# Feed-forward selection products over 128 rows filled with zeros, in place of 74, 42 and 10

## The chip, the cores and the metric

The program runs on one core of one Trainium2 chip. The metric is device time in microseconds (us) of one execution, lower is better. The kernel before took 1863.45 us, the median of three executions from 1862.88 to 1869.68 us.

## The reference

Four residual layers over x of 1024 tokens by 512 features: attention, a feed-forward with 4-bit weights, a second attention, and a mixture of low-rank experts. The change touches the feed-forward alone, which rebuilds its weights from packed integers:

```python
def _dequant(qw, qz, sc, g_idx):
    """W[i,j] = sc[g[i],j] * (wq[i,j] - (zq[g[i],j] + 1))."""
    ...
    return sc[g_idx] * (wq - zq[g_idx])
w_gu = _dequant(qweight_gu, qzeros_gu, scales_gu, g_idx_gu)          # 512 x 2752, 4 groups
inter = jnp.einsum('bsh,hf->bsf', x, w_gu)
gate, up = (inter[..., :INTER], inter[..., INTER:])                  # INTER = 1376
h = jax.nn.silu(gate) * up
w_d = _dequant(qweight_down, qzeros_down, scales_down, g_idx_down)   # 1376 x 512, 10 groups
return jnp.einsum('bsf,fh->bsh', h, w_d)
```

Each row i of a weight belongs to a group g[i], which is data. So each row needs the scale and the zero point of its group.

## The kernel before

**Engines and order.** Each stage is a block in which every engine (TensorE, VectorE, ScalarE, GpSimd, and SyncE, which issues the transfers) has its own instruction list written out by hand; semaphores tie them together. A stage begins for an engine when all have ended the one before.

**Selection.** The rows of scales and zero points are picked by a product with a one-hot matrix: `hot_*` has a 1 where row i belongs to group g, `sel_*` holds the tables. A scale is kept as two parts (a rounded one and the rest) whose sum is the full value. On the partitions (rows of the array) of one tile lie: the scale's high part at rows 0 to 9, its low part at rows 32 to 41, the zero points at rows 64 to 73. A scale is selected by a product that contracts over rows 0 to 41 (42 rows), a zero point for gate and up by one over rows 0 to 73 (74 rows, of which `zero_gu` is zero in rows 0 to 63), and a zero point for down by one over rows 64 to 73 (10 rows).

**Stage s1** (`finish_layer0`, L1594 on) ends the first attention: it projects its output, adds and normalises it, block of 128 tokens by block, in a seam of VectorE, ScalarE, TensorE and GpSimd steps (`Seam`). In between it builds the one-hot tables, and selects and rebuilds the three weight chunks of the first feed-forward tile (`select_first`, `first_weights`). GpSimd clears the tables ahead of it (L1671 to L1674); ScalarE's copy of the scales (L1711) and a transfer of SyncE wait for `sel_zero`.

**Stage f0** (`swiglu`) walks over 11 tiles of 128 features (the last has 96). The eight middle bodies run in a hardware loop of pairs. In the body of tile f TensorE does, in this order:

```
    for h in range(2):
        select(f + 1, 1 - par, h, F_next)       # 4 products of 256 columns
        wait w_lo, hid, added(f*8 + 4h + 2)
        24 products of 512 columns              # gate and up of tile f, tokens half h
        if h == 0: down(f - 1, 1 - par, 1, P)   # 12 products of 512 columns
    select(f + 1, 1 - par, 2, F_next)           # 2 products of 512 columns
    down(f, par, 0, F)                          # 12 products of 512 columns
```

Chunks 0 and 1 are two row blocks each of the gate and up weights, chunk 2 is the down weight. A chunk's select is four products (zero point, scale, zero point, scale, L2098 and L2099) or two (L2089 and L2090). VectorE then computes `diff` = nibble minus zero point (L2038) and `weight` = diff times scale (L2043), ScalarE rounds the weight (`high`, L1988), GpSimd takes the rest (`low`, L1960). All other products are in three parts by the helper `products` (L392), a high and a low part of both sides.

**What TensorE may have to wait for.** `select` of the next chunk waits for `weight_done`, as VectorE reads the banks that it writes. The gate and up products of half 0 write into `core.slots[0]`, in which `down` left the sums of token blocks 0 and 1 (`dn_bank`), so they wait until VectorE has added those two to `acc` (L2054, semaphore `added`); half 1 waits the same way for blocks 4 and 5. VectorE's list in the body: unpack the next nibbles, weights chunk 0, `hid` of half 0 (L2049, waits for ScalarE's `gate`), adds of blocks 4 to 7 of the tile before, weights chunk 1, `hid` of half 1, weights chunk 2, adds of blocks 0 to 3. ScalarE also copies the one-hot columns of the next down tile, 80 rows of them, into `hot_tile` (L1983).

Of the kernel before, what the change touches and what calls it, by code (L numbers as in the profile page):

```python
# [13 lines left out]
F32 = mybir.dt.float32  # L14
# [7 lines left out]
P = 128  # L22
# [1570 lines left out]
def finish_layer0(core, consts, xh, xl, ctxn, wo_h, wo_l, x_src, x_dst, tables, io, zeros_scr):  # L1593
# [4 lines left out]
    with core.stage("s1") as sb:  # L1598
# [32 lines left out]
                   (x_tile[:, :, :], y_tile[:, :, :], spare[:, 0:2 * D].rearrange("p (i d) -> p i d", i=2),  # L1631
                    spare[:, 2 * D:2 * D + Seam.SMALL]), (xh, xl), (core.banks[2], core.banks[3]))
        HOT_BANKS = [(t, min(t + 4, TILES)) for t in range(0, TILES, 4)]
        hot_out = [hot_gu[0:HOT, :]] + [hot_dn[0:HOT, (t0 - KT) * P:(t1 - KT) * P] for t0, t1 in HOT_BANKS[1:]]

        with nc.Block() as block:

            @block.sync
            def _(sp):
                for b in range(2):  # L1640
                    way.load(sp, b)
                sp.wait_ge(zq_set, 1)
                sp.dma_start(zq[0:ZERO_GU, :], io["qzeros_gu"].rearrange("g (i c) -> (g i) c", i=NIBBLES)).then_inc(zq_loaded, 16)
                sp.dma_start(zq[ZERO_GU:ZERO_ROWS, 0:dn_words], io["qzeros_dn"].rearrange("g (i c) -> (g i) c", i=NIBBLES)).then_inc(zq_loaded, 16)
                sp.dma_start(scale_gu, io["scales_gu"]).then_inc(scale_loaded, 16)
                sp.dma_start(scale_dn, io["scales_dn"]).then_inc(scale_loaded, 16)
                sp.dma_start(group[:, :], io["group"]).then_inc(group_loaded, 16)
                sp.dma_start(shift[:, :], io["shift"]).then_inc(group_loaded, 16)
                sp.wait_ge(ids_set, 1)
                sp.dma_start(ids[0:KT, :], io["idx_gu"].rearrange("(f p) -> f p", p=P)).then_inc(ids_loaded, 16)  # L1650
                sp.dma_start(ids[32:32 + FT - 1, :], io["idx_dn"][0:(FT - 1) * P].rearrange("(f p) -> f p", p=P)).then_inc(ids_loaded, 16)
                sp.dma_start(ids[32 + FT - 1:32 + FT, 0:F_LAST],
                             io["idx_dn"][(FT - 1) * P:INTER].rearrange("(a p) -> a p", a=1)).then_inc(ids_loaded, 16)
                for b in range(2, way.RING):
                    way.load(sp, b)
                load_nibbles(sp, io, raw, 0, 0, P, raw_loaded)
                sp.wait_ge(zeros_set, 1)
                sp.dma_start(zeros_scr, zeros[:, :].bitcast(F32)).then_inc(zeros_out, 16)
                sp.wait_ge(zeros_out, 16)
                sp.wait_ge(sel_zero, 3)  # L1660
                sp.dma_start(sel_gu[64:64 + GU_GROUPS, :, :].bitcast(F32).rearrange("g s n -> g (s n)"),
                             zeros_scr[0:ZERO_GU, :].rearrange("(g i) c -> g (i c)", i=NIBBLES)).then_inc(zeros_back, 16)
                sp.dma_start(sel_dn[64:64 + GROUPS, :].bitcast(F32).rearrange("g (i c) -> g i c", i=NIBBLES),
                             zeros_scr[ZERO_GU:ZERO_ROWS, 0:D // NIBBLES].rearrange("(g i) c -> g i c", i=NIBBLES)).then_inc(zeros_back, 16)
                way.sync(sp)

            @block.gpsimd
            def _(pool):
                pool.memset(zq[:, :], 0).then_inc(zq_set, 1)
                pool.memset(ids[:, :], 0).then_inc(ids_set, 1)  # L1670
                pool.memset(hots[:, :, :], 0.0).then_inc(hots_zero, 1)  # L1671
                pool.memset(sel_gu[:, :, :].bitcast(F32), 0.0).then_inc(sel_zero, 1)
                pool.memset(sel_dn[:, :].bitcast(F32), 0.0).then_inc(sel_zero, 1)
                pool.memset(zero_gu[0:64, :].bitcast(F32), 0.0).then_inc(sel_zero, 1)  # L1674
                pool.wait_ge(scale_hi, 1)
                pool.tensor_tensor(sel_dn[32:32 + GROUPS, :], scale_dn, sel_dn[0:GROUPS, :].bitcast(F32),
                                   ALU.subtract).then_inc(scale_lo, 1)
                pool.wait_ge(scale_hi, 2)
                pool.wait_ge(scale_lo, 1)
                pool.tensor_tensor(sel_gu[32:32 + GU_GROUPS, :, :].rearrange("g s n -> g (s n)"), scale_gu,  # L1680
                                   sel_gu[0:GU_GROUPS, :, :].bitcast(F32).rearrange("g s n -> g (s n)"), ALU.subtract).then_inc(scale_lo, 1)
                pool.wait_ge(scale_lo, 2)

                def low_weight(c):
                    pool.wait_ge(w_hi, c + 1)
                    pool.tensor_tensor(chunk_parts[c][1], like(weight[:, c % 2, :], c), chunk_parts[c][0].bitcast(F32),
                                       ALU.subtract).then_inc(w_lo, 1)

                for b in range(4):
                    way.gpsimd(pool, b)  # L1690
                pool.wait_ge(at_turned, 2 * KT)
                pool.memset(ctxn[:, :, :], 0.0).then_inc(acc_zero, 1)
                for b in range(4, TB):
                    way.gpsimd(pool, b)
                    if b > 4:
                        low_weight(b - 5)
                pool.wait_ge(acc_zero, 1)
                pool.wait_ge(w_lo, 3)

            @block.scalar  # L1700
            def _(act):
# [5 lines left out]
                for n in range(KT):  # L1707
                    high(n)
                act.wait_ge(scale_loaded, 32)
                act.wait_ge(sel_zero, 3)  # L1710
                act.activation(sel_dn[0:GROUPS, :], scale_dn, ACT.Copy).then_inc(scale_hi, 1)  # L1711
                for n in range(KT, 2 * KT):
                    high(n)
# [1 line left out]
                for s in range(Seam.STEPS):  # L1715
                    way.scalar(act, s)
                    if 1 <= s < 1 + len(HOT_BANKS):
                        i = s - 1
                        act.wait_ge(hots_turned, i + 1)
                        t0, t1 = HOT_BANKS[i]  # L1720
                        act.activation(hot_out[i], at_banks[i][0:HOT, 0:(t1 - t0) * P], ACT.Copy).then_inc(hot_copied, 1)
                        if i == 0:
                            act.activation(zero_gu[64:HOT, :], at_banks[0][64:HOT, :], ACT.Copy).then_inc(hot_copied, 1)
                    if s in (6, 7, 8):
# [82 lines left out]
            def _(pe):  # L1807
# [8 lines left out]
                def select_first(c):  # L1816
# [8 lines left out]
                    else:  # L1825
                        for i in range(2):
                            k = 2 * c + i
                            zo, so = (t[:, i * 2 * P:(i + 1) * 2 * P].rearrange("p (s n) -> p s n", s=2) for t in (zero, scale))
                            pe.matmul(zo, zero_gu[0:64 + GROUPS, k * P:(k + 1) * P], sel_gu[0:64 + GROUPS, :, 0:P], start=True, stop=True)
                            mm = pe.matmul(so, hot_gu[0:32 + GROUPS, k * P:(k + 1) * P], sel_gu[0:32 + GROUPS, :, 0:P], start=True, stop=True)  # L1830
                    mm.then_inc(selected, 1)

                def project(b):
# [28 lines left out]
def swiglu(core, consts, acc, xh, xl, tables, io, x_src, x_dst, ahead):  # L1862
# [9 lines left out]
    G, GD, WIDE = GU_GROUPS, DN_GROUPS, 2 * INTER  # L1872
    CHUNKS = 3
    with core.stage("f0") as sb:
        hot_tile = sb("hot_tile", [P, 2, P], F32R)
        hot_gu, zero_gu, hot_dn, sel_gu, sel_dn = (tables[n] for n in ("hot_gu", "zero_gu", "hot_dn", "sel_gu", "sel_dn"))
        shift, raw, nibble = tables["shift"], tables["raw"], tables["nibble"]
        diff = sb("diff", [P, 2, HALF])
# [55 lines left out]
        with nc.Block() as block:  # L1934
# [18 lines left out]
            def _(pool):  # L1953
                pool.sem_inc(S["h_lo"], 2)
                pool.sem_inc(S["w_lo"], CHUNKS)
                def low(f, par, c, F):
                    h, l = parts(par, c, F)
                    pool.wait_ge(S["w_hi"], f * CHUNKS + (c + 1))
# [21 lines left out]
            def _(act):  # L1980
                def hot(f, par, F):
                    act.wait_ge(S["selected"], f * CHUNKS)
                    act.activation(hot_tile[0:80, par, 0:F], hot_dn[0:80, bass.ds(f * P, F)].bitcast(F32), ACT.Copy).then_inc(S["hot_copied"], 1)  # L1983

                def high(f, par, c, F):
                    h, l = parts(par, c, F)
# [15 lines left out]
                    if F_next:  # L2002
                        high(f + 1, 1 - par, 2, F_next)

                act.sem_inc(S["hot_copied"], 1)
                act.sem_inc(S["w_hi"], CHUNKS)
                turns(act, body)
                for s in range(Seam.STEPS):
# [69 lines left out]
            def _(pe):  # L2078
# [3 lines left out]
                def select(f, par, c, F):  # L2082
# [1 line left out]
                    if c or not first_tile(f):  # L2084
                        pe.wait_ge(S["weight_done"], f * CHUNKS + c)
                    if c == 2:
                        pe.wait_ge(S["hot_copied"], f + 1)
                        hot = hot_tile[:, par, 0:F]
                        pe.matmul(zero_bank[0:F, :], hot[64:64 + GD, :], sel_dn[64:64 + GD, :], start=True, stop=True)  # L2089
                        mm = pe.matmul(scale_bank[0:F, :], hot[0:32 + GD, :], sel_dn[0:32 + GD, :], start=True, stop=True)  # L2090
                    else:
                        pe.sem_inc(S["own_pe"], 1)
                        for i in range(2):
                            hot = hot_gu[:, (2 * c + i) * P:(2 * c + i + 1) * P]
                            cols = bass.ds(f * P, F)
                            zo, so = (b[:, i * 2 * P:(i + 1) * 2 * P].rearrange("p (s n) -> p s n", s=2)[:, :, 0:F]
                                      for b in (zero_bank, scale_bank))
                            pe.matmul(zo, zero_gu[0:64 + GD, (2 * c + i) * P:(2 * c + i + 1) * P], sel_gu[0:64 + GD, :, cols], start=True, stop=True)  # L2098
                            mm = pe.matmul(so, hot[0:32 + GD, :], sel_gu[0:32 + GD, :, cols], start=True, stop=True)  # L2099
                    mm.then_inc(S["selected"], 1)  # L2100

                def down(f, par, half, F):
# [455 lines left out]
```

## Time and profile before

| | |
|---|---|
| median of 3 executions | 1863.45 us (1862.88 to 1869.68) |
| profiled execution, its own time | 1863.53 us |
| its span, first to last instruction | 1861.8 us |
| stage s1, about | 377 to 440 us of the span |
| stage f0, about | 440 to 663 us |
| busy over the span | PE 91%, PEld 71%, DVE 57%, ACT 43%, POOL 35% |
| mean granted TensorE clock | 0.957 |

PE is TensorE's products, PEld its weight loads, DVE VectorE, ACT ScalarE, POOL GpSimd. The duration shown for a product runs from its start to its end through a pipeline, so products overlap in the listing: what a product costs TensorE is the distance from its start to the start of the next. A granted clock of 1.0 is 2.4 GHz, of 0.5 is 1.2 GHz.

### The profile page before, as it was taken

What the parts mean: (1) busy time and instruction counts of PE and PEld (TensorE: products, weight loads), DVE (VectorE), ACT (ScalarE), POOL (GpSimd) and SP (SyncE); (2) the same over time, 40 slices, a digit from 0 to 9 for tenths busy, and PEclk for the clock granted to TensorE, in tenths of its full rate; (3) what the DMA queues carried; (4) which work ended last, traced back from release to release, by engine and by line L of the source; (5) the groups of instructions that cost most, each with busy time, mean ns of one, the idle gap of its engine ahead of it and who ended that gap; (6) DMA issues with size and microseconds to landing.
All of it is one profiled execution on the core that took longest, in us unless ns stands there. A gap on an engine that the chain in (4) does not pass through costs nothing. (4 is left out here: it accounts for less than half of the span.)

```text
span 1861.8 us, 28199 instructions
## 1 busy us (share of the span) xinstructions
PE 1689.3 (91%) x8934; PEld 1325.4 (71%) x8934; DVE 1056.8 (57%) x2338; ACT 806.0 (43%) x1791; POOL 648.5 (35%) x634
## 2 busy tenths in 40 slices
PE   4979999967999947999999999999999999999666
PEld 3845555455777725888888888888888888888554
DVE  3476777375555473655645646555455555556463
ACT  3137777743222232533534544444444435344342
POOL 3023212142333222533533542534344426334232
PEclk9979999988999969999999999999999999999878
DMA  3632211022112021000000000010000000000101
GB/s 114 131 68 42 32 26 20 2 86 80 46 39 75 0 68 40 23 7 29 23 6 28 23 6 28 23 34 6 23 28 23 6 28 23 17 0 12 58 24 45
DMA packets 64144, 64.66 MB, mean 35 GB/s; under 512 B 6740, under 2 KB 43346, under 8 KB 64061
## 3 DMA queue, kind: packets, MB, share of 16 engines
q1 hardware_dynamic: 64078, 63.85, 12.9%
q8 instruction: 34, 0.56, 0.1%
q14 instruction: 32, 0.25, 0.0%
HBM read 51.71 MB, written 11.69 MB: 34 GB/s over the span
## 5 line engine op out<-in xcount | busy, mean ns | idle before, releaser
L1190 POOL TENSOR_TENSOR a_probs<-a_probs,a_rinv 128x128 f32<-128x128 f32 (+7 forms) x256 | 285.9, 1149 | 593.9 <-DVE a_rinv L1382 593.9
L1399 DVE TENSOR_TENSOR a_pt_l<-bank,a_pt_h 128x256 fp32r<-128x256 f32 (+1 forms) x448 | 219.8, 498 | 384.3 <-ACT a_pt_h L1301 378.2
L1301 ACT ACTIVATE a_pt_h<-bank 128x256 fp32r<-128x256 f32 (+1 forms) x448 | 199.3, 445 | 533.9 <-PE bank L1539 532.7
L1343 DVE CUSTOM_DVE_ANT_0 a_probs<-slot,mask 128x1024 f32<-128x1024 f32 (+7 forms) x256 | 191.8, 752 | 57.1 <-PE slot L392 53.2
L1539 PE MATMUL bank<-ident,a_probs 128*128 128x128 f32 x1152 | 205.1, 278 | 15.4 <-DVE a_pt_l L1399 8.3
L841 DVE CUSTOM_DVE_ANT_0 a_junk<-slot,mask 128x128 f32<-128x128 f32 (+7 forms) x256 | 181.0, 752 | 58.9 <-PE slot L863 57.6
L1264 ACT ACTIVATE a_probs<-a_probs,a_low 128x1024 f32<-128x1024 f32 (+7 forms) x256 | 197.8, 777 | 19.2 <-DVE a_low L1343 16.0
L825 ACT ACTIVATE a_pt<-bank 128x512 f32<-128x512 f32 (+3 forms) x384 | 161.4, 498 | 56.4 <-PE bank L890 53.8
L1539 PEld LDWEIGHTS bank<-ident,a_probs 128*128 128x128 f32 x1152 | 143.1, 142 | 55.7 <-DVE a_pt_l L1399 23.1
L392 PE MATMUL bank<-a_pt_h,a_vh 128*128 128x256 f32 (+1 forms) x448 | 178.2, 398 | 0.0
L392 PE MATMUL slot<-a_kh,a_qh 128*128 128x512 f32 (+3 forms) x384 | 133.7, 348 | 12.7 <-DVE a_vt L1355 5.5
L392 PE MATMUL bank<-a_pt_h,a_vl 128*128 128x256 f32 (+1 forms) x448 | 143.7, 321 | 0.0
L392 PE MATMUL bank<-a_pt_l,a_vh 128*128 128x256 f32 (+1 forms) x448 | 143.7, 321 | 0.0
L392 PE MATMUL slot<-a_kh,a_ql 128*128 128x512 f32 (+3 forms) x384 | 133.4, 347 | 0.0
L392 PE MATMUL slot<-a_kl,a_qh 128*128 128x512 f32 (+3 forms) x384 | 133.0, 346 | 0.0
L392 PE MATMUL slot<-a_wo_h,a_at_h 128*128 128x512 f32 x256 | 100.9, 394 | 1.5 <-DVE a_at_l L1388 1.5
L392 PE MATMUL slot<-xh,a_wqh 128*128 128x512 f32 x256 | 101.9, 398 | 0.0
L392 PE MATMUL slot<-a_wo_h,a_at_l 128*128 128x512 f32 x256 | 100.3, 392 | 0.0
L392 PE MATMUL slot<-xl,a_wqh 128*128 128x512 f32 x256 | 100.2, 392 | 0.0
L392 PE MATMUL slot<-xh,a_wql 128*128 128x512 f32 x256 | 100.1, 391 | 0.0
L392 PE MATMUL slot<-a_wo_l,a_at_h 128*128 128x512 f32 x256 | 100.0, 390 | 0.0
L793 POOL TENSOR_SCALAR_AFFINE_SELECT a_pt<-a_pt 128x512 f32<-128x512 f32 x64 | 40.8, 637 | 149.6 <-ACT a_pt L825 149.6
(303 smaller groups left out, 3676.5 us busy)
## 6 DMA issues: line engine op xcount, KB each, us to landing
wq_raw<-in_L_attn_w_q SPq DMA_DIRECT2D x32, 256.0 KB, 6.2
a_wo_raw<-in_L_attn_w_o SPq DMA_DIRECT2D x32, 256.0 KB
f_raw<-in_L_ffn_qweight_gu SPq DMA_DIRECT2D x80, 64.0 KB, 2.2
a_q_stack<-q_parts SPq DMA_DIRECT2D x30, 128.0 KB
f_raw<-in_L_ffn_qweight_down SPq DMA_DIRECT2D x10, 256.0 KB, 3.4
q_first<-q_parts SPq DMA_DIRECT2D x18, 128.0 KB, 4.6
acc<-in_L_attn_resid SPq DMA_DIRECT2D x2, 1024.0 KB
q_parts<-p_rh SPq DMA_DIRECT2D x8, 256.0 KB, 3.9
```

The costliest lines, as they stand in the source:

```text
L392: mm = pe.matmul(out, w, m, start=start and n == 0, stop=stop and n == len(pairs) - 1)
L793: pool.affine_select(tile, tile, [[0, GH], [1, P]], ALU.is_ge, 0.0, base=0, channel_multiplier=-1).then_inc(sel_done, 1)
L825: act.activation(pt[n % PT][:, j, 0:w], ring_bank(it)[:, 0:w], ACT.Exp, scale=-1.0).then_inc(ring_free, 1)
L841: dve.tensor_tensor_reduce(junk[:, s_home[n][0] * HALF:s_home[n][0] * HALF + w], score_bank(n, 0, w), mask[:, T - w:T], 1.0, 3e38, ALU.add ...
L1190: pool.tensor_tensor(block_of(u, b), block_of(u, b), rinv[:, u % NB, b:b + 1].to_broadcast([P, width(u, b)]), ALU.mult).then_inc(norm_done, 1)
L1264: act.activation(block_of(u, b), block_of(u, b), ACT.Exp, bias=low[:, i, b:b + 1], scale=-1.0, accum_out=sums[:, i, b:b + 1]).then_inc(exp ...
L1301: act.activation(pt_h[:, n % 4, c:HALF], tbank[n % 2][:, c:HALF], ACT.Copy).then_inc(pt_hi, 1)
L1343: dve.tensor_tensor_reduce(block_of(u, b), slot_of(n)[:, 0:w], mask[:, T - w:T], 1.0, 3e38, ALU.add, ALU.min, low[:, i, b:b + 1]).then_inc ...
L1399: dve.tensor_tensor(pt_l[:, n % 4, c:HALF], tbank[n % 2][:, c:HALF], pt_h[:, n % 4, c:HALF].bitcast(F32), ALU.subtract).then_inc(pt_lo, 1)
L1539: t = pe.transpose(tbank[n % 2][:, b * P:(b + 1) * P], block_of(u, b)[:, kb * P:(kb + 1) * P], ident[:, :])
```

## The change

All selection products contract over all 128 rows; the rows that should not count are zeros on the one-hot side. For this `hot_gu` and `zero_gu` are cleared whole, `hot_gu` then gets rows 0 to 63 only, and the down tile has two one-hot tiles, `hot_tile` (rows 0 to 63) and `zero_tile` (rows 64 to 79), cleared once at the start of f0 by GpSimd and filled by two copies of ScalarE per feature tile in place of one. The number, the order and the columns of TensorE's products stay as they were.

```diff
-        hot_out = [hot_gu[0:HOT, :]] + ...
+        hot_out = [hot_gu[0:64, :]] + ...
...
-                pool.memset(zero_gu[0:64, :].bitcast(F32), 0.0).then_inc(sel_zero, 1)
+                pool.memset(zero_gu[:, :].bitcast(F32), 0.0).then_inc(sel_zero, 1)
+                pool.memset(hot_gu[:, :].bitcast(F32), 0.0).then_inc(sel_zero, 1)
...
-                act.wait_ge(sel_zero, 3)
+                act.wait_ge(sel_zero, 4)
...
-                            pe.matmul(zo, zero_gu[0:64 + GROUPS, k * P:(k + 1) * P], sel_gu[0:64 + GROUPS, :, 0:P], start=True, stop=True)
-                            mm = pe.matmul(so, hot_gu[0:32 + GROUPS, k * P:(k + 1) * P], sel_gu[0:32 + GROUPS, :, 0:P], start=True, stop=True)
+                            pe.matmul(zo, zero_gu[:, k * P:(k + 1) * P], sel_gu[:, :, 0:P], start=True, stop=True)
+                            mm = pe.matmul(so, hot_gu[:, k * P:(k + 1) * P], sel_gu[:, :, 0:P], start=True, stop=True)
...
-        hot_tile = sb("hot_tile", [P, 2, P], F32R)
+        hot_tile, zero_tile = sb("hot_tile", [P, 2, P], F32R), sb("zero_tile", [P, 2, P], F32R)
+        tile_zero = core.sem("f0_tile_zero")
...
+                pool.memset(hot_tile[:, :, :].bitcast(F32), 0.0).then_inc(tile_zero, 1)
+                pool.memset(zero_tile[:, :, :].bitcast(F32), 0.0).then_inc(tile_zero, 1)
...
-                    act.activation(hot_tile[0:80, par, 0:F], hot_dn[0:80, bass.ds(f * P, F)].bitcast(F32), ACT.Copy).then_inc(S["hot_copied"], 1)
+                    cols = bass.ds(f * P, F)
+                    act.activation(hot_tile[0:64, par, 0:F], hot_dn[0:64, cols].bitcast(F32), ACT.Copy).then_inc(S["hot_copied"], 1)
+                    act.activation(zero_tile[64:80, par, 0:F], hot_dn[64:80, cols].bitcast(F32), ACT.Copy).then_inc(S["hot_copied"], 1)
...
+                act.wait_ge(tile_zero, 2)
...
-                        hot = hot_tile[:, par, 0:F]
-                        pe.matmul(zero_bank[0:F, :], hot[64:64 + GD, :], sel_dn[64:64 + GD, :], start=True, stop=True)
-                        mm = pe.matmul(scale_bank[0:F, :], hot[0:32 + GD, :], sel_dn[0:32 + GD, :], start=True, stop=True)
+                        pe.matmul(zero_bank[0:F, :], zero_tile[:, par, 0:F], sel_dn[:, :], start=True, stop=True)
+                        mm = pe.matmul(scale_bank[0:F, :], hot_tile[:, par, 0:F], sel_dn[:, :], start=True, stop=True)
...
-                            pe.matmul(zo, zero_gu[0:64 + GD, (2 * c + i) * P:(2 * c + i + 1) * P], sel_gu[0:64 + GD, :, cols], start=True, stop=True)
-                            mm = pe.matmul(so, hot[0:32 + GD, :], sel_gu[0:32 + GD, :, cols], start=True, stop=True)
+                            pe.matmul(zo, zero_gu[:, rows], sel_gu[:, :, cols], start=True, stop=True)
+                            mm = pe.matmul(so, hot_gu[:, rows], sel_gu[:, :, cols], start=True, stop=True)
```

GpSimd's list at the clearing of the tables in stage s1, with the difference in its rows:

```order
 L1673 MEMSET f_sel_dn 128x512
-L1674 MEMSET f_zero_gu 64x512
-L1676 TENSOR_TENSOR f_sel_dn<-s_pack,f_sel_dn 10x512
-L1680 TENSOR_TENSOR f_sel_gu<-s_pack,f_sel_gu 4x2752
+L1674 MEMSET f_zero_gu 128x512
+L1675 MEMSET f_hot_gu 128x512
+L1677 TENSOR_TENSOR f_sel_dn<-s_pack,f_sel_dn 10x512
+L1681 TENSOR_TENSOR f_sel_gu<-s_pack,f_sel_gu 4x2752
```

One clearing of 512 columns has come in ahead of the two subtractions of the scales; the numbers of the lines below it have moved.

ScalarE's list at the start of stage f0, before:

```order
L1979 UNCONDITIONAL_BRANCH
L1983 ACTIVATE f_hot_tile<-f_hot_dn 80x128
L1988 ACTIVATE f_wh<-f_weight 128x512
L1998 ACT_TABLE_LOAD
L1998 ACTIVATE f_gate<-slot 128x512
```

and with the change:

```order
L1983 UNCONDITIONAL_BRANCH
L1988 ACTIVATE f_hot_tile<-f_hot_dn 64x128
L1989 ACTIVATE f_zero_tile<-f_hot_dn 16x128
L1994 ACTIVATE f_wh<-f_weight 128x512
L2004 ACT_TABLE_LOAD
L2004 ACTIVATE f_gate<-slot 128x512
```

A second small copy stands between the first and the rounding of the weight, here and once in each of the other bodies that have a next tile (ten in all).

## Rows read from the trace of the kernel before

**Rows 1.** The page's part 2: granted clock of TensorE in 40 slices, in tenths.
```profile
PEclk9979999988999969999999999999999999999878
```

**Rows 2.** Busy times by window; columns: us, PE, PEld, DVE, ACT, POOL, clock, DMA, GB/s.
```profile
482.00:502.00 20.00, 20.00 (x83) 15.04 (x82) 11.01 (x18) 4.56 (x8) 6.28 (x6) 1.00 0.15 40
```

**Rows 3.** Waits of PE from 449 to 644 us: total us, times, longest.
```profile
PE bank L2098 <- DVE f_weight L2043: 0.7, 1, 0.7
PE slot L392 <- DVE acc L2054: 0.2, 1, 0.2
```

**Rows 4.** Timeline of PE, 498 to 504 us; start, duration, line, operation, tiles.
```profile
498.06 0.39 PE L392 MATMUL slot<-xh,f_wl 128*128 128x512 f32 x1
498.37 0.49 PE L2089 MATMUL bank<-f_sel_dn,f_hot_tile 10*128 10x512 f32 x1
...
499.56 0.40 PE L392 MATMUL slot<-f_dl,f_hh 128*128 128x512 f32 x1
...
502.12 0.28 PE L2098 MATMUL bank<-f_sel_gu,f_zero_gu 74*128 x1
502.33 0.38 PE L2099 MATMUL bank<-f_sel_gu,f_hot_gu 42*128 x1
...
503.26 0.50 PE L392 MATMUL slot<-xh,f_wh 128*128 128x512 f32 x1
503.60 0.39 PE L392 MATMUL slot<-xl,f_wh 128*128 128x512 f32 x1
```

**Rows 5.** Timeline of PEld (weight loads), 461 to 463 us, with idle before them.
```profile
461.68 0.19 PEld L2098 LDWEIGHTS bank<-f_sel_gu,f_zero_gu 74*128 74x128 f32 x1
462.11 0.18 PEld L2099 LDWEIGHTS bank<-f_sel_gu,f_hot_gu 42*128 42x128 f32 x1 [0.24 <-issue]
```

**Rows 6.** Timeline of PE in the second attention, products of 256 columns.
```profile
903.23 0.28 PE L392 MATMUL bank<-a_pt_l,a_vh 128*128 128x256 f32 x1
...
903.70 0.28 PE L392 MATMUL slot<-a_kh,a_ql 128*128 128x256 f32 x1
```

**Rows 7.** Timeline of PE, last feature tile, down products over 96 rows.
```profile
656.93 0.40 PE L392 MATMUL slot<-f_dh,f_hh 96*128 96x512 f32 x1
657.16 0.40 PE L392 MATMUL slot<-f_dl,f_hh 96*128 96x512 f32 x1
```

**Rows 8.** Timeline of ACT and DVE beside Rows 4.
```profile
498.48 0.60 ACT L1998 ACTIVATE f_gate<-slot 128x512 f32<-128x512 f32 x1 [3.61 <-PE slot L392]
...
501.03 1.28 DVE L2054 TENSOR_TENSOR acc<-acc,slot 128x512 f32<-128x512 f32 x2
...
501.69 0.29 ACT L1983 ACTIVATE f_hot_tile<-f_hot_dn 80x128 fp32r x1
```

**Rows 9.** Timeline, tile 9 to tile 10: DVE's adds and the product after them.
```profile
641.52 1.27 DVE L2054 TENSOR_TENSOR acc<-acc,slot 128x512 f32<-128x512 f32 x2
...
642.94 0.44 PE L392 MATMUL slot<-xh,f_wh 128*96 128x512 f32 x1 [0.22 <-DVE acc L2054]
```

**Rows 10.** Timeline, middle of a body: last product of half 0, adds 4 and 5.
```profile
488.51 0.40 PE L392 MATMUL slot<-xh,f_wl 128*128 128x512 f32 x1
...
490.18 1.28 DVE L2054 TENSOR_TENSOR acc<-acc,slot 128x512 f32<-128x512 f32 x2
```

**Rows 11.** Timeline of DVE in body 0 of f0: the first unpacking, with its wait.
```profile
448.60 1.02 DVE L2022 TENSOR_SCALAR f_nibble<-f_raw,f_shift 128x1536 uint32<-128x1536 uint32 x1 [9.57 <-DMA f_raw<-in_L_ffn_qweight_down]
```

**Rows 12.** Timeline of DVE in stage s1: the first diff, with its wait.
```profile
422.75 0.69 DVE L1787 TENSOR_TENSOR s_pack<-f_nibble,slot 128x512 f32<-128x512 uint32 x1 [0.84 <-PE slot L1830]
```

**Rows 13.** Timeline of POOL and ACT in stage s1: table cleared, scales copied.
```profile
381.78 0.52 POOL L1674 MEMSET f_zero_gu<- 64x512 f32 x1
...
383.15 0.63 ACT L1711 ACTIVATE f_sel_dn<-s_pack 10x512 fp32r<-10x512 f32 x1 [2.21 <-DMA s_pack<-in_L_ffn_scales_down]
```

**Rows 14.** Busy times by window, the starts of f0 and of the second attention.
```profile
440.60:447.10 6.50, 6.41 (x14) 4.62 (x15) 0.00 (x0) 0.01 (x1) 0.00 (x0) 0.50 0.37 95
...
700.20:703.20 3.00, 2.98 (x7) 2.42 (x8) 0.74 (x1) 0.00 (x0) 2.84 (x4) 0.50 0.03 9
```

More of the change, by code:

```diff
@@ L1633, in finish_layer0 @@
         HOT_BANKS = [(t, min(t + 4, TILES)) for t in range(0, TILES, 4)]
-        hot_out = [hot_gu[0:HOT, :]] + [hot_dn[0:HOT, (t0 - KT) * P:(t1 - KT) * P] for t0, t1 in HOT_BANKS[1:]]
+        hot_out = [hot_gu[0:64, :]] + [hot_dn[0:HOT, (t0 - KT) * P:(t1 - KT) * P] for t0, t1 in HOT_BANKS[1:]]
         with nc.Block() as block:
@@ L1659, in _ @@
                 sp.wait_ge(zeros_out, 16)
-                sp.wait_ge(sel_zero, 3)
+                sp.wait_ge(sel_zero, 4)
                 sp.dma_start(sel_gu[64:64 + GU_GROUPS, :, :].bitcast(F32).rearrange("g s n -> g (s n)"),
@@ L1720, in _ @@
                         t0, t1 = HOT_BANKS[i]
-                        act.activation(hot_out[i], at_banks[i][0:HOT, 0:(t1 - t0) * P], ACT.Copy).then_inc(hot_copied, 1)
+                        act.activation(hot_out[i], at_banks[i][0:HOT if i else 64, 0:(t1 - t0) * P], ACT.Copy).then_inc(hot_copied, 1)
                         if i == 0:
@@ L2003, in body @@
                         high(f + 1, 1 - par, 2, F_next)
-                act.sem_inc(S["hot_copied"], 1)
+                act.sem_inc(S["hot_copied"], 2)
+                act.wait_ge(tile_zero, 2)
                 act.sem_inc(S["w_hi"], CHUNKS)
@@ L2086, in select @@
                     if c == 2:
-                        pe.wait_ge(S["hot_copied"], f + 1)
-                        hot = hot_tile[:, par, 0:F]
-                        pe.matmul(zero_bank[0:F, :], hot[64:64 + GD, :], sel_dn[64:64 + GD, :], start=True, stop=True)
-                        mm = pe.matmul(scale_bank[0:F, :], hot[0:32 + GD, :], sel_dn[0:32 + GD, :], start=True, stop=True)
+                        pe.wait_ge(S["hot_copied"], f * 2 + 2)
+                        pe.matmul(zero_bank[0:F, :], zero_tile[:, par, 0:F], sel_dn[:, :], start=True, stop=True)
+                        mm = pe.matmul(scale_bank[0:F, :], hot_tile[:, par, 0:F], sel_dn[:, :], start=True, stop=True)
                     else:
@@ L2093, in select @@
                         for i in range(2):
-                            hot = hot_gu[:, (2 * c + i) * P:(2 * c + i + 1) * P]
+                            rows = slice((2 * c + i) * P, (2 * c + i + 1) * P)
                             cols = bass.ds(f * P, F)
```

## The prediction

> **What bounds the kernel now.** Read the page's row of granted clocks first: TensorE runs near full speed almost everywhere [rows 1], so no large stretch is bought back by the clock alone. Next the busy times by window: in the middle of stage f0, 20 us hold 20.00 us of PE against 11.01 of DVE, 4.56 of ACT and 6.28 of POOL, at clock 1.00 [rows 2]. PE is the bound there. Its waits say the same: over 195 us of the stage it waits twice, 0.7 and 0.2 us [rows 3]. What PE issues in f0 is therefore on the path, until something else is late. That "busy" is not all work, though, which only the distances between starts show.
>
> **What a selection costs now.** Two neighbouring products of 512 columns over all rows start 0.2327 us apart: from 499.56 to 502.12 there are eleven such steps, 2.56 us [rows 4]. Products over 96 rows take the same step, 0.23 us from 656.93 to 657.16 [rows 7], so fewer than 128 rows cost nothing as such. From 498.06 (the last product of gate and up) over the two selections of the down chunk to the second product of `down`, 499.56, are 1.50 us [rows 4]; four plain steps would be 0.93. So 0.57 us are extra, for three changes of the number of rows: 128 to 10, to 42, to 128. From 502.12 over the four selections of a gate and up chunk to the second product after them, 503.60, are 1.48 us [rows 4]. Five products of 256 columns over 128 rows start from 903.23 to 903.70, three of them between the two rows, which is 0.117 a step [rows 6]. Four of these and one of 0.233 would be 0.70, so 0.78 us are extra, for four changes (74 to 42, to 74, to 42, to 128; into 74 rows the steps and loads are like those among 128). Both give about 0.19 us a change. The weight loads show what the time is: the load for 74 rows that comes after products over 128 has no idle ahead of it; that for 42 rows behind it, at 462.11, has 0.24 us [rows 5]. A load does not run under a product whose number of rows differs, except 74 beside 128.
>
> **What goes, part by part.** All selections of f0 behind its first chunk look like this. I go by places.
>
> *Middle of a body* (select chunk 1), ten bodies: 0.78 each, 7.8 us. It stays only if nothing is late next. After it the gate and up products of half 1 wait for the adds of blocks 4 and 5. The last product of half 0 starts at 488.51; PE would be ready for half 1 at 488.51 + 13 x 0.2327 + 4 x 0.117 = 492.00. The two adds end at 490.18 + 1.28 = 491.46 [rows 10]. From the end of an add to the product that it releases are 0.15 us: 641.52 + 1.27 = 642.79 to 642.94 [rows 9]. That is 491.61, 0.39 us early. The gain stands.
>
> *From one body to the next* (select chunk 2, `down` half 0, select chunk 0), nine places: TensorE alone would gain 0.57 + 0.78 = 1.35. But the products of half 0 then wait for the adds of blocks 0 and 1, and these hang on the last product of the tile before through ACT and DVE: it starts at 498.06, ACT's gate at 498.48, then DVE's hid, diff, weight, and the adds at 501.03, which end at 502.31 [rows 8]. None of this chain waits for a selection, so it keeps its length. PE would be ready at 498.06 + 15 x 0.2327 + 4 x 0.117 = 502.02, and is released at 502.31 + 0.15 = 502.46. It waits 0.44 us, which it does not now, as it comes at 503.26 [rows 4]. Starting afresh, its second product follows 0.34 us later (as 503.26 to 503.60), at 502.80, where it stands at 503.60 now. The gain is 0.80, not 1.35: nine times, 7.2 us. DVE's adds become the bound of this part of the body.
>
> *Tile 9 to tile 10:* PE waits for the same adds already [rows 9], there is no selection of chunk 0, and chunk 2 ends sooner for nothing. Gain 0.
>
> *First selection of f0:* what it gains is taken by the wait of 0.7 us in front of chunk 1 of body 0 [rows 3], which grows. That wait ends with VectorE's weights of chunk 0, whose unpacking waited 9.57 us for a transfer, until 448.60 [rows 11]. Gain 0.
>
> *Stage s1:* VectorE is the bound there, and its first diff waits 0.84 us for a selection of four products [rows 12]. Three steps of 0.31 become 0.117, 0.6 us sooner, and the other two selections are not waited for. Bounds 0 and 0.6; I take 0.6, since VectorE runs without a gap for 13 us behind this wait.
>
> **What is added.** In s1, one clearing of 512 columns on POOL, 0.52 us by the one beside it; the tables are then ready at 382.30 + 0.52 = 382.82, and ACT's copy that waits for them starts at 383.15, held by a transfer [rows 13]: 0, and at most 0.5 if the transfer came sooner. At the start of f0, two clearings of 256 columns, some 0.5 us by the same row, hold ACT's list; its next work that matters is at 451. A second copy on ACT per tile, 0.29 us as the first [rows 8], stands at 501.98, and ACT is free until the next gate some 7 us later: 0. What a product over 128 rows costs more than one over 42 is bounded by the 0.117 and 0.2327 steps used above, which are of 128 rows: 0.
>
> **Sum.** 7.8 + 7.2 + 0.6 = 15.6 us. The profiled execution took 1863.53 us, 0.08 over the median of 1863.45, so the forecast is **1847.9 us**.
>
> **The rivals.**
>
> *The adds do not bind* (0.17). If DVE's chain is shorter than the ends in the listing suggest, by the 0.44 us of the wait, each of the nine places gains 1.35 in place of 0.80: 5.0 us more, 1842.9. For it: ends of operations overlap their successors by some 0.1 us. Against it: the wait at tile 9 is there already, with the same chain [rows 9].
>
> *The loads still do not run under the products* (0.08): what costs is a load for a short product, not the change in rows. A load of 0.19 and a product of 0.117 end to end are 0.31, just the step between selections now. Then the gate and up parts keep their time, the two down products lose little, and the time stays, 1863.5. The Trainium skill has a rule that speaks for this ("TensorE: Matmul & The Clock Gate", "What overlaps and what doesn't"): a weight load overlaps with products in flight only where its row group differs, which two products over all 128 rows never offer. Against it stands the second attention: products of 256 columns over 128 rows start 0.117 us apart [rows 6], less than one such load takes [rows 5]. Loads of equal rows do run ahead there.
>
> *Slower: the clock steps down in f0* (0.03). PE gets nine new idle places of 0.44 us. At the two starts, TensorE had stood idle for some 3 us or more and ran at 0.50 for 6.5 and 3.0 us of work [rows 14], at 0.43 us a product in place of 0.233; so each us at the low clock loses 0.46. If half of the 188 us of f0's bodies fell to it, that is 94 x 0.46 = 43 us, 1863.5 - 15.6 + 43 = 1891. It decides from 15.6 / 0.46 = 34 us of low clock on. Against it: idle places of 0.7 and 0.2 us [rows 3] are there already, and the windows around them show full clock.
>
> **Range and chances.** A change within 0.5%, 9.3 us, cannot be told from none. The forecast has 0.62; left is 0.10 for something between it and no change, such as a second wait of 0.4 us in each body. After f0 all moves forward by some 16 us, and the clock rises 3.0 us into the work at one start and 6.5 at another [rows 14]; a start that goes from the one to the other gives or takes 3.5 x 0.46 = 1.6 us, and there are two or three. So the forecast's own range is 1844.5 to 1851.5. With the first rival less one such step the low end is 1841; towards the case in between the high end is 1855. Faster 0.87 (0.62, 0.17 and 0.08 of the case between), the same 0.10, slower 0.03.
>
> **What would show each step.** In the profile after: the four selections at steps of 0.12 us and no idle ahead of their loads; PE's waits with about nine of 0.4 to 0.5 us on VectorE's add to `acc`; a body of f0 of 18.5 us in place of 20.1; the wait ahead of body 0's chunk 1 grown to some 1.4 us; no wait on the copies of ScalarE. I am wrong if the steps are still 0.31 (the second rival), if the waits on the adds are missing (the first), or if the clock in f0 is under 0.97 (the third).

## The result and the profile after

The changed kernel took 1850.4 us (median of seven executions, 1847.22 to 1856.27) against 1863.45 (seven, 1861.64 to 1869.68). The ratio is 0.9926, with a 95% interval of 0.9908 to 0.9944: faster by 13 us, 0.7%. The profiled execution took 1853.01 us, span 1851.3; four of the seven were shorter. In a second set of runs the changed kernel took 1849.1 us beside 1865.04 for the kernel before, 15.9 us less.

The page, busy times and granted clock (compare [rows 1]):

```profile
PE 1671.6 (90%) x8934; PEld 1324.2 (72%) x8934; DVE 1056.1 (57%) x2338; ACT 808.4 (44%) x1801; POOL 649.3 (35%) x637
...
PEclk9979999987999958999999999999999999999877
```

The loop of f0 in 20 us, clock 1.00 as before [rows 2], but with 89 products in place of 83, and PE no longer busy throughout:

```profile
480.00:500.00 20.00, 19.81 (x89) 16.17 (x90) 12.59 (x20) 4.86 (x9) 7.25 (x6) 1.00 0.15 40
```

The waits of PE in the stage (compare [rows 3]):

```profile
PE slot L392 <- DVE acc L2061: 2.6, 10, 0.7
PE bank L2104 <- DVE f_weight L2050: 2.6, 1, 2.6
```

Between two bodies the timeline of PE (start, duration, line, operation, tiles, and idle before) now reads as follows; it answers to [rows 4].

```profile
494.08 0.40 PE L392 MATMUL slot<-xh,f_wl 128*128 128x512 f32 x1
494.31 0.39 PE L2095 MATMUL bank<-f_sel_dn,f_zero_tile 128*128 128x512 f32 x1
494.54 0.39 PE L2096 MATMUL bank<-f_sel_dn,f_hot_tile 128*128 128x512 f32 x1
494.77 0.40 PE L392 MATMUL slot<-f_dh,f_hh 128*128 128x512 f32 x1
...
497.58 0.28 PE L2104 MATMUL bank<-f_sel_gu,f_zero_gu 128*128 x1
497.69 0.28 PE L2105 MATMUL bank<-f_sel_gu,f_hot_gu 128*128 x1
497.81 0.28 PE L2104 MATMUL bank<-f_sel_gu,f_zero_gu 128*128 x1
497.93 0.28 PE L2105 MATMUL bank<-f_sel_gu,f_hot_gu 128*128 x1
498.40 0.50 PE L392 MATMUL slot<-xh,f_wh 128*128 128x512 f32 x1 [0.19 <-DVE acc L2061]
498.74 0.40 PE L392 MATMUL slot<-xl,f_wh 128*128 128x512 f32 x1
```

The down selections have steps of 0.23 us, the gate and up ones 0.11 to 0.12 where they had 0.31. Then comes what the extra time had hidden: after 497.93 TensorE could go on at 498.05 and does so at 498.40, released by VectorE's add. The weight loads (PEld) of the same place, to be read against [rows 5]:

```profile
497.58 0.19 PEld L2105 LDWEIGHTS bank<-f_sel_gu,f_hot_gu 128*128 128x128 f32 x1
497.69 0.19 PEld L2104 LDWEIGHTS bank<-f_sel_gu,f_zero_gu 128*128 128x128 f32 x1
...
498.40 0.19 PEld L392 LDWEIGHTS slot<-xh,f_wh 128*128 128x128 f32 x1 [0.40 <-DVE acc L2061]
```

Loads of 0.19 us follow each other every 0.11 to 0.12 us without idle; the one idle is that of the wait. The chain that sets the wait, on ScalarE (ACT) and VectorE (DVE), against [rows 8]:

```profile
494.51 0.60 ACT L2004 ACTIVATE f_gate<-slot 128x512 f32<-128x512 f32 x1 [3.08 <-PE slot L392]
...
497.07 1.28 DVE L2061 TENSOR_TENSOR acc<-acc,slot 128x512 f32<-128x512 f32 x2
...
498.04 0.30 ACT L1989 ACTIVATE f_zero_tile<-f_hot_dn 16x128 fp32r x1
```

The two adds end at 497.07 + 1.28 = 498.35, and PE starts 0.05 us later. The second one-hot copy runs from 498.04, when ScalarE has nothing else to do.

### The profile page after: what moved, and what is told of

It reads as the page before. It is cut to its first block and busy times, and to the rows that moved or that the text cites. A ratio compares the mean times of both kernels' runs of the same rounds, so it can differ in the third digit from the quotient of the medians.

```text
span 1851.3 us, 28216 instructions
## 1 busy us (share of the span) xinstructions
PE 1671.6 (90%) x8934; PEld 1324.2 (72%) x8934; DVE 1056.1 (57%) x2338; ACT 808.4 (44%) x1801; POOL 649.3 (35%) x637
## 5 line engine op out<-in xcount | busy, mean ns | idle before, releaser
L1539 PE MATMUL bank<-ident,a_probs 128*128 128x128 f32 x1152 | 205.1, 278 | 15.4 <-DVE a_pt_l L1399 8.4
```

The source lines that it names most:

```text
L1539: t = pe.transpose(tbank[n % 2][:, b * P:(b + 1) * P], block_of(u, b)[:, kb * P:(kb + 1) * P], ident[:, :])
```

## The experiments

Two measures are used. The time of the kernel scatters by up to 9 us between executions of the same program (the end of this section says where). The length of a **body** of f0 repeats within 0.02 us: it is the distance between the first selection for gate and up in the body of tile 3 and that in the body of tile 8, divided by five. Before, these stand at 502.12 [rows 4] and 602.65, after at 497.58 and 589.75:

```profile
602.65 0.28 PE L2098 MATMUL bank<-f_sel_gu,f_zero_gu 74*128 x1
```

```profile
589.75 0.28 PE L2104 MATMUL bank<-f_sel_gu,f_zero_gu 128*128 x1
```

So a body took 100.53 / 5 = 20.11 us before and takes 92.17 / 5 = 18.43 after.

| kernel (ratio: of the first set of runs) | body, us | median, us | ratio to before (95%) |
|---|---|---|---|
| before | 20.11 | 1863.45 to 1866.35 in the four groups of runs | |
| the change | 18.43 | 1850.4 | 0.9926 (0.9908 to 0.9944) |
| the change, again | 18.45 | 1849.1 | 0.9917 (0.9902 to 0.9933) |
| gate and up alone | 18.53 | 1851.11 | 0.9929 (0.991 to 0.9949) |
| down alone | 19.54 | 1859.4 | 0.9974 (0.996 to 0.9987) |
| rows 0 to 73 | 18.40 | 1850.12 | 0.9919 (0.9903 to 0.9936) |
| rows 0 to 63 for the scales | 20.11 | 1867.3 (one run) | |
| order zero, zero, scale, scale | 19.31 | 1857.6 | 0.9963 (0.9949 to 0.9977) |
| the change, diff first | 18.15 | 1848.44 and 1847.88 | 0.9912 (0.9897 to 0.9928) |
| that, bias products filled too | 18.15 | 1844.61 and 1844.48 | 0.9897 (0.988 to 0.9913) |

The expectations below count their lengths of a body from about 20.0 us before, 0.1 too short; what is compared with them is the gain per body.

**The change again.** No edit.

> The changed kernel again, as the measure for the others of this chip. A body of the feed-forward loop takes 18.4 us; PE's steps between selections are 0.117 us, and about nine waits on VectorE's add. Theory and rival agree here; the time should lie between 1846 and 1857 us, and the part of the scatter over 2 us should go with the us of low clock outside the feed-forward.

Body 18.45, waits of PE on the add 2.6 us in ten, as in the first profile. 1849.1 us (1848.2 to 1852.0).

**Gate and up alone.** The kernel before, with the clearing and the gate and up products of the change:

```diff
-  pe.matmul(zo, zero_gu[0:64 + GD, (2 * c + i) * P:(2 * c + i + 1) * P], sel_gu[0:64 + GD, :, cols], start=True, stop=True)
-  mm = pe.matmul(so, hot[0:32 + GD, :], sel_gu[0:32 + GD, :, cols], start=True, stop=True)
+  pe.matmul(zo, zero_gu[:, (2 * c + i) * P:(2 * c + i + 1) * P], sel_gu[:, :, cols], start=True, stop=True)
+  mm = pe.matmul(so, hot[:, :], sel_gu[:, :, cols], start=True, stop=True)
```

> Only the gate and up selections over 128 rows; the down chunk's stay at 10 and 42. Theory (0.19 us a change of the number of rows, VectorE's add to acc the bound between bodies): each body gains 0.78 in the middle and 0.78 of 0.88 possible between bodies, 1.56 us, so a body takes 18.45 us and the kernel almost the whole gain, 1.0 us less than the full change (about 1850 to 1852). Rival (the adds do not bind, gains add up): the down part is worth its 0.57 us nine or ten times, so this is 5 us slower than the full change.

**Down alone.** The changed kernel, with those two products at 74 and 42 rows again, in stage s1 as well:

```diff
-  pe.matmul(zo, zero_gu[:, rows], sel_gu[:, :, cols], start=True, stop=True)
-  mm = pe.matmul(so, hot_gu[:, rows], sel_gu[:, :, cols], start=True, stop=True)
+  pe.matmul(zo, zero_gu[0:64 + GD, rows], sel_gu[0:64 + GD, :, cols], start=True, stop=True)
+  mm = pe.matmul(so, hot_gu[0:32 + GD, rows], sel_gu[0:32 + GD, :, cols], start=True, stop=True)
```

> Only the down selections over 128 rows; gate and up stay at 74 and 42. Theory: 0.57 us between bodies, nine times, 5.1 us against the kernel before; a body takes 19.45 us, no wait on the adds, 1858.3 us. Together with the run with gate and up alone the gains then sum to some 5 us more than the full change gives. Rival (gains add up): what is left of the full gain, under 1 us if the other run has it all, or 5 us with the other run 5 us slower than the full change.

The gains per body are 1.57 and 0.56 us, where 1.56 and 0.57 were expected. Together they are 2.14 us, but the whole change gives 1.67: 0.46 us a body are lost where the two meet (over the five bodies the gains are 7.86, 2.82 and 8.36 us). The part of PE's waits with gate and up alone, and then with down alone:

```profile
PE slot L392 <- DVE acc L2055: 0.2, 1, 0.2
```

```profile
PE bank L2104 <- DVE f_weight L2050: 1.0, 1, 1.0
PE slot L392 <- DVE acc L2061: 0.7, 1, 0.7
```

Neither half has the eight waits inside the loop. That the gains do not add up is what a chain of another engine does that runs beside both. The time of the kernel says it more coarsely: gate and up alone take 1851.11 us beside 1849.1 for the whole change, the same within the scatter. The expectations name the rival in which the adds do not bind; it would have had 5 us between them and no loss per body.

**VectorE computes the diff first.** The changed kernel; the diff of the down chunk moves ahead of `hid` of half 1, into the time in which VectorE waited for ScalarE's gate:

```diff
                     for h in range(2):
                         if F_next:
                             weights(f + 1, 1 - par, h, F_next)
+                        if F_next and h:
+                            weights(f + 1, 1 - par, 2, F_next, 0)
                         hidden(f, h, F)
...
                     if F_next:
-                        weights(f + 1, 1 - par, 2, F_next)
+                        weights(f + 1, 1 - par, 2, F_next, 1)
```

> The full change, and VectorE computes the diff of the down chunk ahead of hid of half 1, in the time in which it waits for the gate. If VectorE's chain is the bound between bodies, the adds end 0.30 us sooner, PE's waits on them go from 0.35 to 0.05 us in distances between starts, a body takes 18.1 us and the kernel 2.7 us less than the changed one. Rival (the adds only seem to bind, PE restarts slowly for another reason): body and time as in the changed kernel.

```profile
493.14 0.40 PE L392 MATMUL slot<-xh,f_wl 128*128 128x512 f32 x1
...
493.57 0.60 ACT L2004 ACTIVATE f_gate<-slot 128x512 f32<-128x512 f32 x1 [3.08 <-PE slot L392]
...
494.03 0.69 DVE L2051 TENSOR_TENSOR f_diff<-f_nibble,bank 128x512 f32<-128x512 uint32 x1 [4.21 <-PE bank L2106]
...
494.64 0.68 DVE L2064 TENSOR_TENSOR f_hid<-f_gate,slot 128x512 f32<-128x512 f32 x1
...
495.24 0.68 DVE L2043 TENSOR_TENSOR f_weight<-f_diff,bank 128x512 f32<-128x512 f32 x1
...
495.83 1.28 DVE L2069 TENSOR_TENSOR acc<-acc,slot 128x512 f32<-128x512 f32 x2
...
497.00 0.28 PE L2115 MATMUL bank<-f_sel_gu,f_hot_gu 128*128 x1
...
497.17 0.19 PEld L392 LDWEIGHTS slot<-xh,f_wh 128*128 128x128 f32 x1
```

From the last gate and up product, 493.14, to the end of the adds, 495.83 + 1.28, are 3.97 us; in the changed kernel it was 498.35 - 494.08 = 4.27. PE starts the next tile at 4.03 in place of 4.32 after it, just as it is ready. The body is 18.15 us, 0.3 less than with the change, as expected. So the wait was on VectorE's chain. The second set of runs, beside the kernel below:

> The diff-first kernel again, beside the one with filled bias products. By theory 1846 to 1849 us, body of the feed-forward 18.05 us.

1847.88 us (1846.16 to 1848.35). In the first set this kernel took 1848.44 us beside 1849.1 for the change, 0.7 us less where 2.7 were expected, and the intervals of the ratios overlap. The second set has no run of the changed kernel beside it. The body shows the gain; the time does not.

**Rows 0 to 73.** All selections of the changed kernel over 74 rows, e.g.

```diff
-  pe.matmul(zero_bank[0:F, :], zero_tile[:, par, 0:F], sel_dn[:, :], start=True, stop=True)
+  pe.matmul(zero_bank[0:F, :], zero_tile[0:64 + GD, par, 0:F], sel_dn[0:64 + GD, :], start=True, stop=True)
```

> The changed kernel with every selection over rows 0 to 73 in place of 0 to 127. Theory (a product costs extra when its row group, 32, 64 or the whole array, differs from the one before, and anything over 64 rows is the whole array, as the 96-row products showed): as the changed kernel, body 18.4 us, steps 0.117 us, 1849 to 1851 us. Rival (only a full 128 rows run together with 128): back to extra time at the entry and the exit of each selection, at least 2 x 0.19 us per chunk, body 19.1 us or more.

**Rows 0 to 63.** The kernel before, scales of gate and up over 64 rows:

```diff
-  mm = pe.matmul(so, hot[0:32 + GD, :], sel_gu[0:32 + GD, :, cols], start=True, stop=True)
+  mm = pe.matmul(so, hot[0:64, :], sel_gu[0:64, :, cols], start=True, stop=True)
```

> The kernel before with the gate and up scales selected over rows 0 to 63 in place of 0 to 41. Theory (42 rows already stand for a group of 64): no change, body 20.0 us, steps of 0.31 us between selections. Rival (rows left over in a group are what costs): the steps shrink to 0.117 us and the body to 18.5.

PE in a body of the one and of the other:

```profile
487.25 0.28 PE L2104 MATMUL bank<-f_sel_gu,f_zero_gu 74*128 x1
487.37 0.28 PE L2105 MATMUL bank<-f_sel_gu,f_hot_gu 74*128 x1
487.49 0.28 PE L2104 MATMUL bank<-f_sel_gu,f_zero_gu 74*128 x1
487.61 0.28 PE L2105 MATMUL bank<-f_sel_gu,f_hot_gu 74*128 x1
```

```profile
491.33 0.28 PE L2098 MATMUL bank<-f_sel_gu,f_zero_gu 74*128 x1
491.55 0.39 PE L2099 MATMUL bank<-f_sel_gu,f_hot_gu 64*128 x1
491.86 0.38 PE L2098 MATMUL bank<-f_sel_gu,f_zero_gu 74*128 x1
492.17 0.38 PE L2099 MATMUL bank<-f_sel_gu,f_hot_gu 64*128 x1
```

With 74 rows for all, steps of 0.12 us and a body of 18.40; with 64 in place of 42, steps of 0.31 and a body of 20.11, as before. It is neither 128 rows nor the count as such that matters. Products over 74, 96 [rows 7] and 128 rows follow each other at the plain step. What costs is to go between these and products over 42 or 64 rows; where between 64 and 74 the border lies was not tried. 10 and 42 rows following each other cost too: in the kernel before, the down selection over 42 rows starts 0.42 us after that over 10, at 498.37 [rows 4], where a plain step is 0.23:

```profile
498.79 0.50 PE L2090 MATMUL bank<-f_sel_dn,f_hot_tile 42*128 42x512 f32 x1
```

This fits the row groups of the Trainium skill: "TensorEngine Tiling (Array Packing)", "Tiling Modes", says that the array works as one, as two groups of 64 rows or as four of 32, and that a change of mode drains it. The trace agrees, with about 0.19 us a change.

**Zero, zero, scale, scale.** The kernel before, its rows untouched; only the order within a chunk is another, in f0:

```diff
-  for i in range(2):
...
-      pe.matmul(zo, zero_gu[0:64 + GD, (2 * c + i) * P:(2 * c + i + 1) * P], sel_gu[0:64 + GD, :, cols], start=True, stop=True)
-      mm = pe.matmul(so, hot[0:32 + GD, :], sel_gu[0:32 + GD, :, cols], start=True, stop=True)
+  for bank, table, n in ((zero_bank, zero_gu, 64 + GD), (scale_bank, hot_gu, 32 + GD)):
+      for i in range(2):
...
+          mm = pe.matmul(to, table[0:n, (2 * c + i) * P:(2 * c + i + 1) * P], sel_gu[0:n, :, cols], start=True, stop=True)
```

> The kernel before with the four gate and up selections of a chunk in the order zero point, zero point, scale, scale, rows still 74 and 42, in the loop of f0 only. Theory (each change of the row group costs 0.19 us): two changes in place of four, 0.38 us less per chunk, two chunks a body, body 19.24 us, 7 us less than before, about 1857.5. Rival (each short product costs, not the change): body 20.0 us and time as before.

```profile
486.97 0.40 PE L2097 MATMUL bank<-f_sel_gu,f_zero_gu 74*128 x2
487.30 0.50 PE L2097 MATMUL bank<-f_sel_gu,f_hot_gu 42*128 x2
487.73 0.50 PE L392 MATMUL slot<-xh,f_wh 128*128 128x512 f32 x1
488.06 0.39 PE L392 MATMUL slot<-xl,f_wh 128*128 128x512 f32 x1
```

From the first selection to the second product behind the four are 1.09 us, where the kernel before has 1.48 [rows 4]. The body is 19.31 us, 0.40 less per chunk for two changes fewer, and the kernel takes 1857.6 us. The products are the same as before, so it is the changes that cost, not the short products.

**Bias products filled.** In the mixture at the end, each token block adds a bias by two products over one row. On top of the diff-first kernel, GpSimd clears three tiles and the products contract over 128 rows:

```diff
-  bias, bias_h, bias_l = sb("bias", [1, D]), sb("bias_h", [1, D], F32R), sb("bias_l", [1, D], F32R)
-  one_h = sb("one_h", [1, P], F32R)
+  bias, bias_h, bias_l = sb("bias", [1, D]), sb("bias_h", [P, D], F32R), sb("bias_l", [P, D], F32R)
+  one_h = sb("one_h", [P, P], F32R)
...
+  for t in (bias_h, bias_l, one_h):
+      pool.memset(t[:, :].bitcast(F32), 0.0).then_inc(bias_zero, 1)
```

> The kernel that computes the diff first, and in the mixture at the end the two bias products of each token block contract over 128 rows of zeros and one row of values in place of 1. Theory: PE's steps around them go from 0.33 us to 0.23, 0.39 us less for each of eight blocks, 3.1 us of PE; but PE waits for ACT and GpSimd in that stage, so of it 0 to 2 us reach the end. Rival (a row count of 1 behaves otherwise than 42): the steps stay.

> If the bias products' 3.1 us of PE reach the end in part, this is 1 to 3 us under the diff-first kernel on the same chip; if PE's waits in the mixture hide them, the two agree within 1 us, and the 3.8 us between their first medians were the clock's scatter.

```profile
1778.67 0.39 PE L392 MATMUL slot<-m_wh,xl 128*128 128x512 f32 x1
1778.90 0.39 PE L2423 MATMUL slot<-m_bias_h,m_one_h 128*128 128x512 f32 x1
1779.13 0.40 PE L2424 MATMUL slot<-m_bias_l,m_one_h 128*128 128x512 f32 x1
1779.36 0.60 PE L385 MATMUL bank<-ident,m_xn 128*128 128x128 f32 x4
```

The steps are 0.23 us, where the diff-first kernel has 0.32 to 0.34, so 1 row costs as 42 do. In both pairs of profiles the way from the bias products of the first block to those of the fourth takes 15.08 us in place of 16.09, 0.34 a block; behind the fourth block TensorE waits for ScalarE, GpSimd and VectorE. The medians are 1844.61 and 1844.48 against 1848.44 and 1847.88, 3.8 and 3.4 us less (only the second pair ran on the same chip). That is more than the 0 to 2 and then 1 to 3 us expected, and the intervals overlap. How much of it is the bias and how much the clock stays open. It is the fastest of the kernels run.

**The scatter.** Up to where TensorE starts the second attention, the two profiles of the changed kernel agree within 0.4 us. From there to the last product the first has 1155.1 us and the second 1151.7. The windows of clock show where: 706.0 to 709.4 in the one,

```profile
706.00:709.40 3.40, 3.40 (x11) 2.83 (x11) 0.97 (x2) 0.60 (x1) 0.00 (x0) 0.53 0.76 223
```

and in the other:

```profile
706.00:709.40 3.40, 3.40 (x17) 2.68 (x16) 0.85 (x2) 0.60 (x1) 0.00 (x0) 1.00 0.80 214
```

The same work, 11 products in 3.4 us at 0.53 in place of 17 at 1.00. Summed over the granted clock's records, TensorE had 65.3 us of the low level from that start on in the first and 55.0 in the second. Over the ten profiles of all kernels but those with filled bias products, the sum goes from 47.3 to 67.6 us and the stretch from 1148.3 to 1157.5 us, about 0.45 us for each us of low clock. Why one execution has such a step and the next has not, no run shows. In the profile before it was 54.2 and 1150.3.

## Why the prediction held, and where it was off

The time of 1850.4 lies 2.5 us over the forecast of 1847.9, inside the forecast's own range, and the gain was 13.1 us where 15.6 were summed; the second set of runs had 15.9. The mechanism is the one forecast. That the parts add up so closely is partly luck: the places between bodies gave 0.7 us more than their term, stage s1 0.3 more, and the first body lost 1.6 us that the sum did not have.

*What a change of rows costs.* 0.19 us, from the distances between starts. Confirmed in four ways: gate and up alone (0.79 a chunk for four changes), down alone (0.56 for three), two changes fewer (0.40), and filled bias products (0.34 a block for two).

*Middle of a body*, 0.78: holds; no wait stands ahead of half 1.

*From one body to the next*, the adds as the next bound, 0.80: the mechanism holds, the size was 0.88 (from 498.06 to 503.26 are 5.20 us before [rows 4], from 494.08 to 498.40 are 4.32 after). The release took 0.05 us behind the listed end of the add, where I had taken 0.15 from tile 9 [rows 9]; the wait is 0.35 us between starts, where 0.44 was worked out. In the list of waits it shows as some 0.2 us each, 2.6 in all, since that counts from the listed end of the product before. The row that I named there, nine waits of 0.4 to 0.5, was too high for both reasons. The body is 18.43 us in place of the 18.5 named.

*Tile 9 to tile 10*, 0: holds. TensorE's wait there grew from 0.2 us [rows 9] to 0.7.

*First selection of f0*, gain 0: right that the wait for the nibbles takes it, wrong in what follows. The wait ahead of chunk 1 grew to 2.6 us, where I had 1.4, since here the clock rose 3.6 us after the start of f0 and not after 6.5 [rows 14]. Behind the wait the clock was low:

```profile
439.60:443.20 3.60, 3.60 (x11) 2.98 (x12) 0.00 (x0) 0.62 (x2) 0.00 (x0) 0.53 0.34 87
443.20:450.00 6.80, 4.20 (x19) 3.19 (x18) 2.40 (x3) 0.26 (x1) 0.00 (x0) 0.99 0.41 118
450.00:453.40 3.40, 3.40 (x11) 2.88 (x12) 1.09 (x2) 2.62 (x4) 1.27 (x1) 0.53 0.45 133
```

TensorE worked 4.20 of 6.8 us, and the 3.4 us after that ran at the low level. From the first selection of chunk 1, at 449.85, to that of chunk 2 are 7.58 us in body 0 and 5.98 in the bodies of the loop; in the kernel before it was 6.89 and 6.83. That is 1.6 us lost in body 0, which my sum did not have: the clock's step behind a wait in the first body is the term that was missed. I had tied such a step to idle of 3 us or more. No run changed this wait alone, so that the wait brings the step is argued from where it stands.

*Stage s1*, 0.6: from its first product to that of f0 there are 62.93 us before and 62.05 after, 0.9 less; the second profile has 0.7. But the kernel with the order zero, zero, scale, scale, whose stage s1 is that of before, had 61.8, and the one with rows 0 to 63 had 64.0. So the runs do not show this term.

*What was added*, 0: holds for TensorE, which has no wait on a one-hot tile or on the clearing. ScalarE's first copy, at 439.69, did wait for the clearing at the start of f0, as foreseen, and nothing waited for it.

*The stage in all.* At the restart of TensorE for the second attention the profiles of before and after stand at

```profile
700.22 0.77 PE L392 MATMUL slot<-xh,a_wkvh 128*128 128x512 f32 x1 [6.28 <-POOL a_wkvl L1157]
684.83 0.76 PE L392 MATMUL slot<-xh,a_wkvh 128*128 128x512 f32 x1 [6.27 <-POOL a_wkvl L1157]
```

They are 15.4 us apart; 0.4 of this was there before s1 began. So 15.0 us came from the change in this execution, where 15.6 had been summed. The 1150 us behind then took 4.8 us longer, with 11 us more of the low level. I had allowed two or three steps of 1.6 us there as range, not as forecast, and that was the right size.

*The rivals.* That the adds do not bind is ruled out by the halves and by the diff-first kernel. That loads do not run under products of full rows is ruled out by [rows 6] and now by loads 0.11 us apart. The rule of the Trainium skill cited for it ("TensorE: Matmul & The Clock Gate", "What overlaps and what doesn't") does not hold here for products one behind another over all rows, and the runs with 74 and 42 rows show the reverse: loads wait where the row groups differ, 0.24 us in [rows 5]. A stepped-down clock in the loop did not come: 1.00 in the loop, with nine more waits.

## What to carry to other kernels

Read the cost of a product from the distance between starts, and look at the rows of its neighbours: short contractions between full ones cost 0.2 us at each change here. Filling them with zeros takes that away, and only ordering them by their rows took away half of it in the gate and up chunks. Before adding up such gains, walk the chain of the other engines from the last common point: two gains of 1.57 and 0.56 us a body gave 1.67, as an add of VectorE was 0.35 us behind, and moving one operation of VectorE gave most of that back. Where a gain of 1% is to be judged in a kernel with such clock steps, measure the stage between two products of the trace, not only the whole.

## What the runs showed of the hardware

A wait of 2.6 us of TensorE, after 6.8 us in which it was at full clock and worked 4.20, was followed by 3.4 us at 1.2 GHz. In the profile of before the wait at that place was 0.72 us, and no low clock followed. Over all twelve profiles, a low stretch of 3.4 us followed in ten, with waits of 0.96 to 2.99 us, and none in two, with waits of 0.72 and 0.93. As 0.96 (down alone) and 0.93 (zero, zero, scale, scale) lie next to each other on either side, the length of the wait alone does not tell the two apart.

The clock's rise at the start of f0 came 3.2 to 3.7 us after the first selection in all eight profiles of the five kernels whose gate and up selections all run over more than 64 rows, and after 4.7 to 6.8 us in the four kernels with 42 or 64 rows among them. Whether the short products or the moment of the start is the cause was not tried.

A change between full rows, 42 and 10 rows costs about 0.19 us on average, spread over the steps beside it: 0.57 us for the three of a down chunk, 0.78 for the four of a gate and up chunk. What one direction costs alone the starts do not tell.
